# Experts in eight steps with one slice each for the second product, weights in 4 KB runs, and gathers from an earlier step

## What was changed

The slices of each expert become four instead of five: the second product is one slice with a moving operand of 256 columns in place of two slices with 128. The numbering of the hidden units inside a half becomes `m*4 + i`, so that a partition's four rows of `wo` are one run of 4 KB in memory, and the first product takes its weights from `wi` at a stride of four elements. The loads of `wi` go out five steps ahead, those of `wo` six and five steps ahead, both three before. The expert steps end 20 steps earlier, so the gathers start at step 91 where they started at step 111. The sums of the gathered rows are two a step from step 111 in place of four a step from step 129, and the fold is at step 124 in place of 133.

```diff
+WI_AHEAD, WO_AHEAD = 5, 6
-MOE_KINDS = (("up", 0, 0), ("down", -1, 0), ("up", 0, 1), ("down", -1, 1), ("xin", 1, 0))
-MOE_END = MOE_FROM + 2 * (len(MOE_KINDS) * E + 4)
+MOE_KINDS = (("up", 0, 0), ("down", -1, 0), ("up", 0, 1), ("xin", 1, 0))
+MOE_END = MOE_FROM + 2 * (len(MOE_KINDS) * E + 2)
 GATHER = MOE_END + 4
-SUMS = 4
-SUM = GATHER + TOPK * NT + 2
-FOLD = SUM + TOPK * NT // SUMS
 LATE = 2
+SUMS = 2
+SUM = GATHER + TOPK * NT + 4
+FOLD = max(SUM + TOPK * NT // SUMS, (2 * (H - LATE) - 1) * QD + LOUT + 1)
...
-        wo = xn[:].rearrange("p (c t) d -> p c (t d)", c=2).rearrange("p c (f d) -> p c f d", d=P)
+        wo = xn[:].rearrange("p (c i) d -> p c i d", c=UP)
...
-                    ahead = moe_slice(n + 3)
+                    ahead = moe_slice(n + WI_AHEAD)
                     if ahead and ahead[0] == "up":
...
-                    ahead = moe_slice(n + 3)
-                    if ahead and ahead[0] == "down":
-                        k = 2 * ahead[1] + ahead[2]
-                        ge(sp, down_done, k - 1)
-                        sp.dma_start(wo[:, k % 2], i["wo"][ahead[1]].rearrange("(t p) d -> p t d", p=P)[
-                            :, :, P * ahead[2]:P * (ahead[2] + 1)]).then_inc(wo_in[k % 2], 16)
+                    for half in range(UP):
+                        ahead = moe_slice(n + WO_AHEAD - half)
+                        if ahead and ahead[0] == "down":
+                            e = ahead[1]
+                            ge(sp, down_done, e)
+                            sp.dma_start(wo[:, half], i["wo"][e].rearrange("(c m i) d -> m c i d", c=UP, m=P)[:, half]).then_inc(wo_in[half], 16)
...
-                                last = t_.matmul(aux[:, f * CAP:(f + 1) * CAP], wi[:, k % 2, h, f * P:(f + 1) * P], xinT[:, e % 2, h],
+                                last = t_.matmul(aux[:, f * CAP:(f + 1) * CAP], wi[:, k % 2, h].rearrange("p (m i) -> p i m", m=P)[:, f], xinT[:, e % 2, h],
...
-                            last = t_.matmul(aux[:, 0:P], hid[:, e % 2, f, :], wo[:, k % 2, f, :], start=f == 0, stop=f == FT - 1)
+                            last = t_.matmul(aux[:, 0:D], hid[:, e % 2, f, :], xn[:, f, :], start=f == 0, stop=f == FT - 1)
...
+                        if n == GATHER + NT:
+                            pool.wait_ge(unfolded_ready, NT * NB * (H // NB))
...
-                    if SUM <= n < FOLD:
+                    if SUM <= n < SUM + TOPK * NT // SUMS:
```

More of the change, by code:

```diff
@@ L438, in moe_loads @@
                             :, :, UW * ahead[2]:UW * (ahead[2] + 1)]).then_inc(wi_in[k % 2], 16)
+                    ahead = moe_slice(n + 3)
                     if ahead and ahead[0] == "xin":
@@ L444, in moe_loads @@
                         sp.dma_start(xin[:], ein[e * CAP:(e + 1) * CAP]).then_inc(xin_in, 16)
-                    ahead = moe_slice(n + 3)
-                    if ahead and ahead[0] == "down":
-                        k = 2 * ahead[1] + ahead[2]
-                        ge(sp, down_done, k - 1)
-                        sp.dma_start(wo[:, k % 2], i["wo"][ahead[1]].rearrange("(t p) d -> p t d", p=P)[
-                            :, :, P * ahead[2]:P * (ahead[2] + 1)]).then_inc(wo_in[k % 2], 16)
+                    for half in range(UP):
[4 more added lines that the diff above has]
+                            sp.dma_start(wo[:, half], i["wo"][e].rearrange("(c m i) d -> m c i d", c=UP, m=P)[:, half]).then_inc(wo_in[half], 16)
                     behind = moe_slice(n - 3)
-                    if behind and behind[0] == "down" and behind[2] == 1:
+                    if behind and behind[0] == "down":
                         e = behind[1]
-                        sp.wait_ge(eres_ready, 2 * (e + 1))
+                        sp.wait_ge(eres_ready, e + 1)
                         sp.dma_start(eout[e * CAP:(e + 1) * CAP], eres[:]).then_inc(eout_out, 16)
@@ L707, in shared_bank @@
                     if what == "down":
-                        k = 2 * e + j
-                        pe.wait_ge(wo_in[k % 2], 16 * (k // 2 + 1))
+                        pe.wait_ge(wo_in[0], 16 * (e + 1))
+                        pe.wait_ge(wo_in[1], 16 * (e + 1))
                         pe.wait_ge(hid_ready, UP * (e + 1))
                         for f in range(FT):
-                            last = t_.matmul(aux[:, 0:P], hid[:, e % 2, f, :], wo[:, k % 2, f, :], start=f == 0, stop=f == FT - 1)
+                            last = t_.matmul(aux[:, 0:D], hid[:, e % 2, f, :], xn[:, f, :], start=f == 0, stop=f == FT - 1)
                         last.then_inc(down_done, 1)
@@ L889, in shared_bank @@
                     if what == "down":
-                        k = 2 * e + j
                         ge(act, eout_out, 16 * e)
-                        act.wait_ge(down_done, k + 1)
-                        a.mul(eres[:, j * P:(j + 1) * P], aux[:, 0:P], 0.5).then_inc(eres_ready, 1)
-                        act.wait_ge(eres_ready, k + 1)
+                        act.wait_ge(down_done, e + 1)
+                        a.mul(eres[:], aux[:, 0:D], 0.5).then_inc(eres_ready, 1)
+                        act.wait_ge(eres_ready, e + 1)
                         act.sem_inc(aux_free, 1)
@@ L1420, in _ @@
                         k = UP * e + j
-                        ge(dve, down_done, 2 * (e - 1))
+                        ge(dve, down_done, e - 1)
                         dve.wait_ge(ht_ready, k + 1)
```

## The program it belongs to

```python
xn = layernorm(x)                       # x: (8, 1024, 256), one row of 1024 tokens per core
# attention: 16 heads of 16, with relative positions clipped to +-64
logits = (q k^T + rel_k + rel_q + pos_pos) / 4
attn = softmax(logits);  a = attn v + attn a_v
# experts: 8 groups (one per core), 8 experts, two per token, 128 rows per expert
h = gelu(expert_in @ wi[e])             # (128, 256) @ (256, 1024)
expert_out = h @ wo[e]                  # (128, 1024) @ (1024, 256)
out = sum over the two experts of gate * expert_out at the token's row
y = x + a + out
```

## The kernel as it stood

| what | before |
|---|---|
| time, median of 3 runs | 530.81 us (530.16 to 531.87) |
| the profiled execution's own time | 532.64 us |
| span of its slowest core (core 1) | 530.8 us |
| PE busy | 434.6 us (82%) |
| DVE busy | 335.2 us (63%) |
| ACT busy | 287.0 us (54%) |
| POOL busy | 275.2 us (52%) |
| chain of waits: PE, DVE, POOL, DMA | 50%, 17%, 8%, 8% |

### One profiled run, no edit

One profiled execution on the slowest core, in us unless ns is written; L12 is line 12 of the kernel. 1 busy time (PEld: TensorE's weight loads), 2 busy tenths in 40 slices (PEclk: granted clock), 3 DMA queues, 4 the chain that ended last, 5 costly groups with the idle time before them and its releaser, 6 DMA issues.

```text
span 530.8 us, 15491 instructions; the slowest of 8 cores (523.3 to 530.8 us)
## 1 busy us (share of the span) xinstructions
PE 434.6 (82%) x5670; PEld 342.0 (64%) x5670; DVE 335.2 (63%) x1032; ACT 287.0 (54%) x712; POOL 275.2 (52%) x420
## 2 busy tenths in 40 slices
PE   0497985668878999969799999989999999987745
PEld 0256852245557777758588787767878878765624
DVE  5858338786564666856636667757566676766343
ACT  1050215245473566746645577656765777876722
POOL 9312024658834456663536366554654655588611
PEclk9996769567798999999979999989999999999958
DMA  7028973456565355677674555787935344557952
GB/s 199 4 82 269 226 201 114 152 194 224 150 190 178 94 149 149 190 210 244 191 227 133 143 163 136 205 251 200 283 87 149 98 129 126 158 148 83 68 95 80
DMA packets 78966, 84.55 MB, mean 159 GB/s; under 512 B 7272, under 2 KB 63046, under 8 KB 78892
## 3 DMA queue, kind: packets, MB, share of 16 engines
q1 hardware_dynamic: 77356, 80.41, 51.9%
q0 software_dynamic: 1536, 3.15, 5.6%
HBM read 51.22 MB, written 33.36 MB: 159 GB/s over the span
## 4 chain that ended last, share of the span: by engine, by line
PE 50%; DVE 17%; issue 9%; POOL 8%; DMA 8%; ACT 3%; SPq 3%; DVEq 1%; POOLq 0%; another core or an unknown queue 0%; ACTq 0%
PE po L667 10%; PE aux L704 6%; PE aux L712 6%; PE pk L584 5%; PE tpy L640 4%; PE tpx L626 3%; PE lg L613 3%; POOL unfolded L1043 3%; DMA band<-eout,row_from 3%; PE lg L618 2%; DVE least L1406 2%; DVE lg L1410 2%; DVE qlin L1146 2%; DMA opnd<-lo 2%; DMA consts<-in_consts 2%
## 5 line engine op out<-in xcount | busy, mean ns | idle before, releaser
L1043 POOL TENSOR_TENSOR unfolded<-band,consts 128x256 f32<-128x256 f32 x128 | 91.8, 733 | 52.2 <-DVE band L1327 28.9
L1375 DVE TENSOR_REDUCE least<-lg 128x1 f32<-128x512 f32 x128 | 87.9, 687 | 41.7 <-PE lg L613 38.7
L988 ACT ACTIVATE probT<-tpx 128x512 f32<-128x512 f32 x128 | 77.4, 605 | 53.4 <-PE tpx L626 47.9
L1406 DVE TENSOR_REDUCE least<-lg 128x1 f32<-128x256 f32 (+1 forms) x128 | 54.6, 426 | 76.5 <-PE lg L618 74.5
L667 PE MATMUL po<-probT,vals 128*18 128x128 f32 (+1 forms) x2048 | 77.9, 283 | 1.0 <-POOL nearA L1100 0.5
L1000 ACT ACTIVATE prob<-lg,nmax 128x256 f32<-128x256 f32 x128 | 60.8, 475 | 31.2 <-DVE nmax L1414 24.4
L640 PE MATMUL tpy<-consts,prob 128*128 128x128 f32 x256 | 55.4, 299 | 10.1 <-issue 6.6
L667 PEld LDWEIGHTS po<-probT,vals 128*18 128x18 f32 (+1 forms) x2048 | 49.3, 99 | 15.6 <-issue 8.7
L626 PE MATMUL tpx<-qa,ka 105*128 105x128 bf16 x512 | 52.5, 228 | 5.7 <-DVE acc L1367 3.1
L1004 ACT ACTIVATE probT<-tpy 128x256 f32<-128x256 f32 x128 | 48.9, 382 | 9.3 <-PE tpy L626 7.1
L613 PE MATMUL lg<-ka,qa 105*128 105x512 bf16 x128 | 50.5, 395 | 2.2 <-DMA qa<-sums_d 1.5
(11 more groups left out here) (204 smaller groups left out, 887.4 us busy)
## 6 DMA issues: line engine op xcount, KB each, us to landing
prow<-prob SPq DMA_DIRECT2D x96, 128.0 KB
near<-prow SPq DMA_DIRECT2D x64, 128.0 KB
wi<-in_wi SPq DMA_DIRECT2D x16, 512.0 KB, 6.2
xn<-in_wo SPq DMA_DIRECT2D x16, 512.0 KB, 5.4
skew<-qlin SPq DMA_DIRECT2D x14, 512.0 KB, 4.0
band<-skew SPq DMA_DIRECT2D x12, 576.0 KB, 6.5
prow<-prob SPq DMA_DIRECT2D x32, 96.0 KB
skewed_first<-skew SPq DMA_DIRECT2D x4, 576.0 KB, 7.8
```

What stands on the lines that cost most here:

```text
L988: a.activation(places(NT // 2, NT), tpx[:], ACT.Exp, scale=-1.0).then_inc(tpx_read, 1)
L1043: p.tensor_tensor(unfolded[:, n % NU], band[:, hd % NB, t:t + 2].rearrange("p s c -> p (s c)"), fmask[:], ALU.mult).then_inc(unfolded_read ...
L1375: v.tensor_reduce(found[:, 0:1], bank(far_bank(n)), AX.X, ALU.min).then_inc(far_least, 1)
L1406: v.tensor_reduce(found[:, 1:2], yb[:, end:], AX.X, ALU.min)
```

## A guess before measuring

Scores and values bound TensorE through most of the loop, no engine the end, where waits for gathers counted; 530.8 - 16 (end) + 6 (given back) - 7 (expert steps) = about 514 us, range 503 to 526.

## Measured

Run time went up by 4.5%.

The changed kernel takes 555.08 us (554.63 to 555.90, 4 runs) against 531.33 us of the kernel before beside it: a ratio of 1.0452, 95% interval 1.0428 to 1.0476. The profiled execution took 555.90 us, its slowest core (core 2) has a span of 554.1 us.

What follows compares the result with a forecast made beforehand.

Steps and rivals of the forecast that it cites:

- A gain of 7 us in the expert steps: Expert steps: earlier weight loads with longer runs and eight fewer slices to hand over the shared bank save 7 us.
- the sentence on the other side: First product's weight loads: if each of 256 strided loads takes twice 0.19 us, some 25 us added, ending near 539 us.
- TensorE's 18.0 us of idle time ahead of the first product are late weights: Expert steps: TensorE's 18.0 us idle, no releaser shown, read as late weights; loads five and six steps ahead remove some.
- The second product as one long slice moves the same columns as the two before: Second product in the expert steps: the matmul columns stay the same after the change.
- 13 us of waiting for the gathers and 3 us of sums and clock leave the end, 16 us: Kernel's end: gathers 20 steps earlier remove VectorE's wait, 13 us, and 3 us for sums and clock together, 16 us.
- 6 us are given back by the sums, the fold and late gathers: Later steps: sums two a step between scores, the fold, and gathers perhaps unfinished at step 111 cost 6 us.

## Looking back

### Why the forecast of 514 us was wrong

The main cause of the 24 us is the order in which TensorE reads the first product's weights. The change numbers the hidden units so that the second product's weights `wo` can be loaded in 4 KB runs, and pays with the first product's weights `wi` at a stride of four f32. A 128 x 128 weight load then takes 329 ns in place of 192, a slice (16 loads and matmuls) of the first product 3.79 us in place of 1.95, and TensorE bounds the loop there. With only that undone the kernel took 534.93 us, level with the 534.28 us of the kernel before beside it; with only that added, the kernel before took 551.59 us.

The forecast of 514 us missed the measured 555 by 41 us, and the stride is about half of that: with it taken out, 534.93 us is still 21 us above the forecast. So the other terms were too hopeful as well, for reasons of their own. Point by point (a step is one head and one tile of queries, 128 in all; the expert steps are taken as 20 to 110):

- **A gain of 7 us in the expert steps, with the stride put at nothing in the sum.** This is the step that failed. Step 110 ended 20.1 us later. The cost of the strided loads was seen and left in the sentence on the other side, at some 25 us, with a chance of 0.07 for slower; it measured 29.4 us of matmul time, of which 20.2 us left the kernel when the stride was taken out and 17.3 us entered the kernel before when it was added. The 25 us do not follow from the forecast's own words, as 256 loads at 0.19 us are 49 us, so coming near the right size was luck. No row that the forecast stood on held a strided load, so nothing in them spoke for a free stride; leaving its price out of the sum was the error, and one chance in fourteen far too little.
- **TensorE's 18.0 us of idle time ahead of the first product are late weights, and earlier loads take some away.** It went entirely: the idle time ahead of this line is zero after. But the 18.0 us were four pauses counted twice, on the weight loads and on the matmuls; the matmuls waited 8.4 us. Without the stride little of it became time: TensorE then waited longer for other transfers, the expert's rows (7.0 us) and the band (4.9 us at once).
- **The second product as one long slice moves the same columns as the two before.** Nothing speaks against it: 3.62 us for one, twice 1.95 before.
- **13 us of waiting for the gathers and 3 us of sums and clock leave the end, 16 us.** Right in kind, too large in size: from step 127 to the end it is 21.6 us after 32.9, a gain of 11.3 us, with a granted clock of 0.97 in the last stretch after 0.76.
- **6 us are given back by the sums, the fold and late gathers.** Too small: from step 110 to 127 it was 14.5 us. The sums cost about what was thought, 5.7 us (steps 112 to 119 took 23.7 us with them and 18.0 us when the sums ran eight steps later). The larger part was a pause of 10.8 us, and the forecast had the wrong engine waiting: it thought of VectorE, which asks for the gathered rows at step 111. TensorE waits there for the window of probabilities that each step sends through memory, whose store took 12.31 us and whose load 10.79 us while the gathers took 64.9% of the DMA engines' time. With the gathers left out the step took 2.1 us; with the sums eight steps later it still took 10.9 us. Pause and sums together are 16.5 us; where the stretch won 2 us back no run tells. At the end of the kernel before, the same traffic fell into a stretch where VectorE was waiting anyway: a store like this one was waited for up to 11.3 us from 456 to 520 us, and TensorE lost 1.6 us to a window.

Stride apart, the change gives and takes about the same. With the stride taken out, the kernel is 0.8 us behind the kernel before at step 110 (3.3 us if counted from step 19), with the gathers among these steps already paid; they cost 5.6 us there in the strided kernel, so the expert steps alone won an estimated 2 to 5 us, which is within what two profiles differ by. Then 13.7 us are lost from step 110 to 127 and 11.6 us won at the end. That is why 534.93 us came out without the stride and not 514.

The Trainium skill, page "SBUF - State Buffer", section "Specifications (TRN2)", says that SBUF, the on-chip memory in which these weights lie, has lines of 16 bytes, and that two reads of a line are needed for its full rate, with a penalty at each new line. The traces agree with this: a stride of 8 bytes leaves two weights a line and loads in 196 ns, a stride of 16 leaves one and loads in 329 ns. By that rule alone the stride of four would have been put in the sum and the stride of two not.

The Trainium skill, page "DMA: Bandwidth & Descriptors", section "Queues, rings and completion order", says that each DMA engine takes turns between its queues, a whole packet at a time. This agrees with a store that takes 12.31 us beside the gathers' queue; how the engines took their turns no run here shows.

What stays open: whether gathers spread over more steps would keep the 11 us at the end without the pause, and whether runs of 4 KB for `wo` gain anything at all. Neither was tried by itself; with `wo` in 1 KB runs and no stride the kernel took 534.93 us, in 2 KB runs and a stride of two 534.34 us.

### What to carry to other kernels

When a layout is turned to make a transfer's runs longer, look at who reads the other side of it: here longer runs of `wo` put a stride on the weights of another matmul, and 0.14 us on each of 256 loads outweighed all that the loads gained. If a stride is needed, try half of it: here a stride of 8 bytes cost 4 ns a load where 16 bytes cost 137. Before taking a slow matmul for a strided one, look at the granted clock, which at 0.50 left nearly the same load time (333 ns). When an idle time is read from a row that holds weight loads and matmuls together, count each pause once. And a transfer moved out of an idle end still has to share the DMA engines with whatever runs where it lands: look there for the short transfers that every step waits on, not only for the wait that was removed.

### What the runs showed of the hardware

- Loading 128 x 128 f32 weights from neighbouring columns took 192 ns, at a stride of 8 bytes 196 ns, at a stride of 16 bytes 329 ns; the matmuls behind them, of 128 columns, rose from 275 to 281 and 397 ns. At a granted clock of 0.50, loads from neighbouring columns took 333 ns (16 loads from 265 to 269 us in the kernel before).
- Sixteen indirect gathers of 128 rows of 1 KB were issued over some 38 us; from 465 to 486 us their queue took 64.9% of the DMA engines' time, at 66 GB/s for all queues. A store of a window (96 or 128 KB) beside them took 12.31 us; without them SyncE's queue never waited over 2.6 us for one from 440 to 475 us, and with them up to 7.1 us in the same window.
- Removing one late transfer left others: with the weights early and the stride gone, TensorE waited 7.0 us for the expert's rows (1.4 us in the kernel before) and up to 4.9 us at once for the band (0.8 us before).
